# Biases put into PSUM by VectorE, four gathers by single rows, and layer one in products of 256 columns (DeepFM, 512 samples)

**Profile.** The page is one execution under the profiler, slowest core; times in us unless marked ns, Lnnn a source line. Parts: engine busy times, 40 slices in busy tenths (PEclk is TensorE's granted clock), DMA queues, the critical chain, the costliest instruction groups (busy, mean ns, idle before and its releaser), DMA issues.

```text
span 140.0 us, 8895 instructions
## 1 busy us (share of the span) xinstructions
PE 112.3 (80%) x3712; PEld 97.0 (69%) x3712; DVE 62.1 (44%) x344; ACT 16.3 (12%) x82; POOL 95.9 (68%) x105
## 2 busy tenths in 40 slices
PE   0000096299999998989999998899999999999892
PEld 0000094188898897878788977777898979788772
DVE  1511206011638372817283727263646373636361
ACT  0000050002020202020202020202020202020201
POOL 0777877778777787777877778777787777877100
PEclk9999999856999999999999999999999999999999
DMA  0889789521111111111111111111111111111000
GB/s 6 197 295 391 217 268 374 152 26 15 20 19 21 22 20 19 13 17 20 22 19 23 17 19 20 15 16 18 22 19 20 16 18 22 20 21 17 9 5 7
DMA packets 7510, 8.67 MB, mean 62 GB/s; under 512 B 3327, under 2 KB 5584, under 8 KB 7469
## 3 DMA queue, kind: packets, MB, share of 16 engines
q10 hardware_dynamic: 3049, 6.23, 13.4%
q0 software_dynamic: 3232, 1.71, 10.5%
q1 hardware_dynamic: 1188, 0.15, 0.8%
HBM read 8.08 MB, written 0.00 MB: 58 GB/s over the span
## 4 chain that ended last, share of the span: by engine, by line
PE 75%; DMA 10%; ACTq 9%; issue 4%; DVE 1%; ACT 0%; DVEq 0%
PE ps L343 37%; PE ps L361 21%; DMA w_sb<-w 9%; PE ps L375 7%; PE ps L351 4%; ACTq L178 3%; PE ps L368 3%; ACTq L427 2%; DMA slot<-slots 2%; ACTq L172 1%; PE ps_row L395 1%; PE ps_row L392 1%; PE ps_row L389 1%; ACTq L423 0%; PE ps L382 0%
## 5 line engine op out<-in xcount | busy, mean ns | idle before, releaser
L201 POOL DMA_INDIRECT quad_rows<-table,row_id x93 | 88.0, 946 | 28.4 <-issue 28.4
L343 PE MATMUL ps<-w_sb,x_t 128*32 128x128 f32 (+1 forms) x1792 | 66.6, 283 | 19.0 <-DVE x_t L257 17.4
L343 PEld LDWEIGHTS ps<-w_sb,x_t 128*32 128x32 f32 (+1 forms) x1792 | 51.0, 113 | 24.2 <-issue 23.5
L361 PE MATMUL ps<-w_sb,h_t 128*32 128x128 f32 x1024 | 33.9, 278 | 5.2 <-DMA w_sb<-w 4.3
L361 PEld LDWEIGHTS ps<-w_sb,h_t 128*32 128x32 f32 x1024 | 29.2, 111 | 7.5 <-DMA w_sb<-w 4.8
L299 DVE TENSOR_SCALAR r<-ps 128x128 f32<-128x128 f32 x32 | 8.7, 272 | 25.9 <-PE ps L343 25.9
L257 DVE STREAM_TRANSPOSE x_t<-quad_rows 128x32 f32<-128x32 f32 x96 | 15.8, 188 | 7.6 <-DMA quad_rows<-table,row_id 6.6
L451 ACT ACTIVATE s_sq<-ps 32x32 f32<-32x32 f32 x16 | 3.0, 187 | 82.0 <-PE ps L382 82.0
L375 PE MATMUL ps<-w_sb,h_t 128*32 128x64 f32 x512 | 11.5, 228 | 0.7 <-DVE h_t L315 0.5
L320 DVE SCALAR_TENSOR_TENSOR r<-ps,out_weight 128x64 f32<-128x64 f32 x16 | 3.6, 224 | 18.9 <-PE ps L375 17.9
L201 POOL DMA_INDIRECT pair_rows<-table,row_id x8 | 7.7, 962 | 5.5 <-DVE row_id L233 3.4
(11 more groups left out here) (36 smaller groups left out, 50.4 us busy)
## 6 DMA issues: line engine op xcount, KB each, us to landing
quad_rows<-table SPq DMA_DIRECT2D x288, 0.1 KB
w_sb<-w ACTq DMA_DIRECT2D x7, 512.0 KB, 8.5
w_sb<-w ACTq DMA_DIRECT2D x2, 1024.0 KB
quad_rows<-table ACTq DMA_DIRECT2D x96, 0.1 KB
quad_rows<-table,row_id POOLq DMA_INDIRECT x93, 3.3
w_sb<-w ACTq DMA_DIRECT2D x1, 312.0 KB
pair_rows<-table,row_id POOLq DMA_INDIRECT x8, 5.8
slot<-slots SPq DMA_DIRECT2D x1, 87.0 KB, 2.4
```

Source lines behind the costliest of these rows:

```text
L201: pool.indirect_dma_start(out=dst, out_offset=None, in_=table, in_offset=bass.IndirectOffsetOnAxis(ap=row_id[:, at:at + 1], axis=0),).then ...
L343: mm = nc.tensor.matmul(in_quarter(l0_out[n % 2][half], j), x_t[0:rows_, k, cols[n]], quarter(w0_sb[0:rows_, k, :], j)[:, some], start=(i ...
L361: mm = nc.tensor.matmul(in_quarter(l1_out, j), h1_t[:, n, c, :], quarter(w1_sb[:, c, :], j), start=False, stop=(c == M1 - 1), skip_group_c ...
```

**Timings so far.**

| | us |
|---|---|
| median of 3 runs | 142.11 (141.32 to 142.8) |
| the profiled execution, its own time | 141.93 |
| span of that execution | 140.0 |
| PE (TensorE matmuls) busy | 112.3 (80%) |
| DVE (VectorE) busy | 62.1 (44%) |
| ACT (ScalarE) busy | 16.3 (12%) |
| POOL (GpSimd) busy | 95.9 (68%) |
| L343, layer one, PE busy, 1792 records | 66.6 |
| L351 and L368, bias products, PE busy | 7.1 and 5.1 |

**Computes.**

```python
F, V, D, DENSE, HID = 26, 12500, 32, 13, (1024, 512, 256)     # all float32
emb = emb_tables[f_idx, x_sparse]; lin = lin_tables[f_idx, x_sparse]
fm_logit = 0.5 * ((s * s).sum(-1) - (emb * emb).sum((1, 2)))  # s = emb.sum(axis=1)
h = concatenate([emb.reshape(512, 832), x_dense], axis=1)
h = relu(h @ W0 + b0); h = relu(h @ W1 + b1); h = relu(h @ W2 + b2)
return sigmoid(lin.sum(1) + fm_logit + (h @ Wout + bout)[:, 0])
```

**Modification.** Layer one's products take 256 weight columns, not 128, into one PSUM bank, for all blocks but the last, which keeps its two halves in two banks. VectorE copies the biases of layers two and three into PSUM ahead of the products, which are opened once with zeros. Four gathers, in place of three, go by single rows, 80 rows of each on the SyncE queue and 48 on ScalarE's, there 16 after each of the first twelve blocks; none is issued any longer ahead of the loads of W1. `logits(n - 1)` and its sigmoid move into block n, and the end of `sum_block` becomes `finish_part`, after `dnn`.

```diff
@@ -20,12 +20,11 @@
 BLOCKS = 16
 RING = 4
 QUARTERS = P // BLOCK
-BY_ROW = ((4, 7), (4, 11), (4, 15))
-LOADED = 8
+BY_ROW = ((4, 5), (4, 9), (4, 13), (4, 15))
+LOADED = 32
 BATCHES = len(BY_ROW) * P // LOADED
-ACT_WEIGHTS = range(16, 18)
-ACT_SINGLE = [range(18 + n, 19 + n) for n in range(10)]
-SP_BATCHES = (range(0, 16), range(28, 48))
+SP_ROWS = [(unit * P + a, n) for unit in range(4) for a, n in ((0, 32), (32, 32), (64, 16))]
+ACT_ROWS = {n: (n // 3 * P + 80 + n % 3 * 16, 16) for n in range(12)}
 
 
 def gather_order():
...
@@ -96,9 +95,8 @@
         part = sb("part", [P, BLOCKS])
         pair_part = sb("pair_part", [P, PAIRS])
         emb_sum = sb("emb_sum", [P, BATCH])
-        bias_row = sb("bias_row", [1, H2 + H3])
-        one_row = sb("one_row", [1, BLOCK])
-        out_weight = sb("out_weight", [P, H3 // QUARTERS])
+        spread = sb("spread", [P, (H3 + H2 + H3) // QUARTERS])
+        zero_row = sb("zero_row", [1, P])
         r1 = sb("r1", [P, BLOCKS, H1 // QUARTERS])
         r2 = sb("r2", [P, BLOCKS, H2 // QUARTERS])
         h1_t = sb("h1_t", [P, BLOCKS, M1, BLOCK])
...
@@ -155,9 +155,20 @@
         logit_done = sem("logit_done")
         probs_ready = sem("probs_ready")
 
-        l0_out = [[ps1[:, 2 * n + half, 0, 0:P] for half in range(2)] for n in range(2)]
+        l0_whole = [ps1[:, 2 * n, :, :].rearrange("p a b -> p (a b)")[:, 0:H1 // QUARTERS] for n in range(2)]
+        l0_halves = [ps1[:, 2 + half, 0, 0:P] for half in range(2)]
+
+        def l0_out(n):
+
+            if n == BLOCKS - 1:
+                return l0_halves
+            return [l0_whole[n % 2][:, half * P:(half + 1) * P] for half in range(2)]
+
         l1_out = ps2[:, 0, 0, 0:H2 // QUARTERS]
         l2_out = ps2[:, 1, 0, 0:H3 // QUARTERS]
+        out_weight = spread[:, 0:H3 // QUARTERS]
+        l1_bias = spread[:, H3 // QUARTERS:(H3 + H2) // QUARTERS]
+        l2_bias = spread[:, (H3 + H2) // QUARTERS:]
         s_out = ps3[0:BLOCK, 0, 0:D]
         row_out = ps_row[0:1, 0:BLOCK]
         cols = [slice(b * BLOCK, (b + 1) * BLOCK) for b in range(BLOCKS)]
@@ -166,26 +177,27 @@
 
         table_bytes = table.rearrange("a b -> (a b)").bitcast(U8)
 
-        def fetch_rows(queue, engine, batches):
+        def fetch_rows(queue, engine, first, count):
+            batch, at = divmod(first, LOADED)
             queue.wait_ge(first_bytes_ready, 1)
-            for batch in batches:
-                _, at = nc.values_load_multi_w_load_instructions(
-                    first_byte[batch:batch + 1, :], engines=[engine], min_val=0, max_val=(rows - 1) * ROW_BYTES,
-                    skip_runtime_bounds_check_because="VectorE has clamped these rows into the table")
-                for single, byte in enumerate(at, batch * LOADED):
-                    unit, p = divmod(single, P)
-                    q, b = BY_ROW[unit]
-                    queue.dma_start(quad_rows[p:p + 1, q, b, :].bitcast(U8),
-                                    table_bytes[bass.ds(byte, ROW_BYTES)].rearrange("(a b) -> a b", a=1)
-                                    ).then_inc(row_landed[unit], 16)
+            _, bytes_ = nc.values_load_multi_w_load_instructions(
+                first_byte[batch:batch + 1, at:at + count], engines=[engine], min_val=0,
+                max_val=(rows - 1) * ROW_BYTES,
+                skip_runtime_bounds_check_because="VectorE has clamped these rows into the table")
+            for single, byte in enumerate(bytes_, first):
+                unit, p = divmod(single, P)
+                q, b = BY_ROW[unit]
+                queue.dma_start(quad_rows[p:p + 1, q, b, :].bitcast(U8),
+                                table_bytes[bass.ds(byte, ROW_BYTES)].rearrange("(a b) -> a b", a=1)
+                                ).then_inc(row_landed[unit], 16)
 
         @block.sync
         def _(sp):
             sp.dma_start(slot[:, :, 0:FIRST], slots[:, :, 0:FIRST]).then_inc(slot_loaded[0], 16)
             sp.dma_start(single_slot[:], single_slots).then_inc(single_slot_loaded, 16)
             sp.dma_start(slot[:, :, FIRST:GATHERS], slots[:, :, FIRST:GATHERS]).then_inc(slot_loaded[1], 16)
-            for batches in SP_BATCHES:
-                fetch_rows(sp, mybir.EngineType.SP, batches)
+            for first, count in SP_ROWS:
+                fetch_rows(sp, mybir.EngineType.SP, first, count)
 
             whole = out.rearrange("(a b) -> a b", a=1)
             last = (BLOCKS - 1) * BLOCK
@@ -218,6 +230,7 @@
         def _(dve):
             nc.vector.memset(warm[:], 0.0).then_inc(warm_set, 1)
             nc.vector.memset(weight[:], 0.5).then_inc(weight_set, 1)
+            nc.vector.memset(zero_row[:], 0.0).then_inc(zero_row_set, 1)
 
             def row_ids(piece, some):
                 raw, row0 = slot[:, 0, some], slot[:, 1, some]
@@ -245,7 +258,6 @@
                                            ).then_inc(first_bytes_ready, 1)
             row_ids(1, slice(FIRST, GATHERS))
             nc.vector.memset(s_sq[:], 0.0).then_inc(zeroed, 1)
-            nc.vector.memset(one_row[:], 1.0).then_inc(one_set, 1)
 
             def turn_quads(n, quads):
                 for q in quads:
@@ -258,8 +270,6 @@
                                         ).then_inc(x_ready[n], 1)
 
             def sum_block(n):
-                half, pair = n % 2, n // 2
-                rows_ = slice(half * PAIR, (half + 1) * PAIR)
                 dve.wait_ge(x_ready[n], SLICES)
                 nc.vector.tensor_reduce(emb_sum[:, cols[n]],
                                         x_t[:, 0:QUADS, cols[n]].rearrange("p q b -> p b q"),
@@ -269,6 +279,10 @@
                 dve.wait_ge(emb_step, n + 1)
                 nc.vector.tensor_tensor(emb_sum[0:PAIR, cols[n]], emb_sum[0:PAIR, cols[n]],
                                         x_t[0:PAIR, TAIL_SLICE, cols[n]], ALU.add).then_inc(emb_ready, 1)
+
+            def finish_part(n):
+                half, pair = n % 2, n // 2
+                rows_ = slice(half * PAIR, (half + 1) * PAIR)
                 dve.wait_ge(lin_ready, n + 1)
                 dve.wait_ge(squares_ready, n + 1)
                 nc.vector.scalar_tensor_tensor(part[:, n:n + 1], quad_sq[:, n:n + 1], -0.5, quad_lin[:, n:n + 1],
@@ -291,12 +305,15 @@
 
             turn_pair(0)
             turn_quads(0, range(QUADS))
-            dve.wait_ge(out_weight_loaded, 16)
+            dve.wait_ge(spread_loaded, 16)
+            dve.wait_ge(opened, 2)
+            nc.vector.tensor_copy(l1_out, l1_bias).then_inc(l1_biased, 1)
+            nc.vector.tensor_copy(l2_out, l2_bias).then_inc(l2_biased, 1)
             for n in range(BLOCKS):
                 more = n + 1 < BLOCKS
                 for part_ in range(2):
                     dve.wait_ge(l0_done, 2 * n + part_ + 1)
-                    nc.vector.tensor_scalar(r1[:, n, part_ * P:(part_ + 1) * P], l0_out[n % 2][part_], 0.0, None,
+                    nc.vector.tensor_scalar(r1[:, n, part_ * P:(part_ + 1) * P], l0_out(n)[part_], 0.0, None,
                                             ALU.max).then_inc(r1_ready, 1)
                     dve.wait_ge(r1_ready, 2 * n + part_ + 1)
                     nc.vector.transpose(h1_t[:, n, part_ * M1 // 2:(part_ + 1) * M1 // 2, :],
@@ -315,10 +332,15 @@
                 nc.vector.transpose(h2_t[:, n], r2[:, n, :].rearrange("p (c i) -> p c i", i=BLOCK)
                                     ).then_inc(h2_t_ready, 1)
                 if more:
+                    nc.vector.tensor_copy(l1_out, l1_bias).then_inc(l1_biased, 1)
                     turn_quads(n + 1, [2])
                 dve.wait_ge(l2_done, n + 1)
-                nc.vector.scalar_tensor_tensor(r3[:, n, :], l2_out, 0.0, out_weight[:], ALU.max, ALU.mult,
+                nc.vector.scalar_tensor_tensor(r3[:, n, :], l2_out, 0.0, out_weight, ALU.max, ALU.mult,
                                                accum_out=dnn[:, n:n + 1]).then_inc(dnn_ready, 1)
+                if more:
+                    dve.wait_ge(dnn_ready, n + 1)
+                    nc.vector.tensor_copy(l2_out, l2_bias).then_inc(l2_biased, 1)
+                finish_part(n)
                 if more:
                     turn_quads(n + 1, [3, 4, 5])
 
@@ -337,21 +359,35 @@
                     if n == 0:
                         pe.wait_ge(w0_loaded[k], 16)
                     pe.wait_ge(x_ready[n], i + 1)
+                    if n < BLOCKS - 1:
+                        for j in range(QUARTERS):
+                            mm = nc.tensor.matmul(in_quarter(l0_whole[n % 2], j), x_t[0:rows_, k, cols[n]],
+                                                  quarter(w0_sb[0:rows_, k, :], j),
+                                                  start=(i == 0), stop=(i == SLICES - 1), skip_group_check=True)
+                        if i == SLICES - 1:
+                            mm.then_inc(l0_done, 2)
+                        continue
                     for half in range(2):
                         some = slice(half * M1 // 2, (half + 1) * M1 // 2)
```

(70 more changed lines are left out.)

**Estimate beforehand.** The prediction took the last gather to set the end, once TensorE catches up: 142.1 - 1.25 (one gather fewer) - 0.6 (TensorE's backlog) + 0.35 (longer tail) = 140.6 us, 8 times in 10 between 139.0 and 142.0.

**Outcome.** Change in run time: +2.2%.

The changed kernel takes 145.14 us (median of 4 runs, 144.69 to 145.73) beside 142.46 us before: a ratio of 1.0218, 95% interval 1.0137 to 1.0299. It is slower.

The account below looks back on a forecast made before the run.

Parts of the forecast that it names:

- ScalarE's 16 row issues fit beside its other work: ScalarE, each block: 16 single-row issues fit, as its results are asked for half a block later; no time counted.
- a clock that falls by pauses: TensorE, pausing each block for tiles, loses its clock, tail slow too: about 144 us; slower by over 1% given 0.14.
- The last tile is there at about 131.1 us: End of the gathers: last tile landed at about 131.1 us, before about 132.4, and this sets the end.
- the saving of one gather (1.25 us): GpSimd's gather stream: one gather fewer makes the last one 1.25 us earlier.
- The bias products off TensorE, 0.59 us a block, make it catch up: TensorE, each block: 0.35 + 0.24 us less, some 9 us in all; it catches the gathers in the second half.
- Products of 256 columns stream the same columns, so I count nothing: Layer one on TensorE: wider products stream the same columns, so no time was counted for them.
- TensorE's backlog of 0.6 us at the end: Last block's layer one, first half: 0.6 us of TensorE's lag goes, ending at about 131.8 us, before 133.6.
- The tail, 0.35 us longer by estimate: Last block's end, 6.4 us: two part operations and two logit products now follow layer three's last VectorE operation, adding 0.35 us.

**Why the prediction was wrong.**

The prediction was 140.6 us, faster by a little over 1%; measured were 145.14 us, 2.2% slower. In what follows a block's "ReLU" is the first ReLU behind its layer one, and its period is the time from one block's ReLU to the next.

- **"ScalarE's 16 row issues fit beside its other work": right for ScalarE, wrong for the DMA, and the step that cost most.** A gather's tile may be used only with the last of 16 semaphore increments. With 16 rows a block on ScalarE's queue, beside SyncE's rows, this increment came up to 3 us behind the other fifteen. TensorE waited for tiles of blocks 10 and 11 and then ran at the lower clock from 105 to 112 us (granted 0.53): blocks 11 and 12 took 19.1 us, before 13.1. With the rows as before the delay and that stretch were gone. The prediction named this way to slower, a clock that falls by pauses, but it had the pauses come from a TensorE that outran the gathers. Here they came from gathers that landed late, and the loss was over after two blocks; the tail ran at full speed.
- **"The last tile is there at about 131.1 us": wrong.** The sum took the saving of one gather (1.25 us) and left out what takes its place. The last gather did come earlier: it landed at 130.2 us, before at 132.0. But SyncE's queue issues single rows to the very end, and the change gives it 320 of them, not 288. The last one was issued at 133.2 us and there at 134.4 us, before at 130.0 and 131.3. In the changed kernel itself this was not yet the wait that came last, as VectorE reached the tile only at 135.2 us. With VectorE's transposes moved ahead it was: VectorE waited 3.62 us for the row, and the last block's layer one ended at 135.6 us, 2 us later than in the kernel before. So no saving on TensorE could have made the kernel with these rows faster than the one before. When 16 of those rows were then moved to ScalarE's queue, and nothing else, the ratio to the kernel before went from 1.0236 to 1.0079. Of the 3.1 us between the two profiled spans 1.9 us lie ahead of the last block's ReLU and 1.2 us behind it, where with the wait for the row its layer two ran at the lower clock, and without that wait at the full one.
- **The bias products off TensorE, 0.59 us a block, make it catch up: the saving was real and was given back.** TensorE's matmuls were busy 105.3 us instead of 112.3, but the period from block 2 to 8 was 7.16 us, before 6.91. Over these six blocks TensorE waited 5.2 us for transposes that stood behind the bias copy and the part operations on VectorE (up to 1.1 us a block), and some 0.4 us a block for layer one's result in `h_t`. Before, its waits in these blocks were 1.4 us in all, none of them for VectorE. With the rows as before (three gathers by rows, 8 a block on ScalarE's queue), the transposes moved ahead brought the period from 7.08 to 6.41 us and the time from 143.91 to 142.48 us; the halves of layer one put back instead brought 6.88 us and 142.39 us. The prediction counted what left TensorE and not what was put into VectorE's order ahead of what TensorE waits for.
- **"Products of 256 columns stream the same columns, so I count nothing": right for the stream** (1.94 us for four slices beside 1.96), wrong for the wait they make. The two halves of layer one end together, so nothing of the first is ready ahead of the second. Halves put back took the wait for `h_t` from 2.5 to 1.3 us over six blocks. The rest is there with halves too and was not there before; that the bias product, which stood in this place, had filled it is likely, and no run shows it.
- **TensorE's backlog of 0.6 us at the end: not to be had.** Even with rows as before, transposes first and the part operations early, the last block's layer one ended at 133.44 us, before at 133.62 us. There block 14's last tile, not block 15's, sets the end: it was taken at about 126.4 us, and a whole turn of the loop follows, 6.1 us from its ReLU to the next. That kernel is level with the one before (0.9999, interval 0.9952 to 1.0045), with biases in PSUM and 256 columns in it. Nor does a fourth gather by rows bring this tile earlier: with the rows shared evenly between the queues its gather was issued 1.1 us earlier, was under way for 5.04 us instead of 3.77, and landed 0.1 us later.
- **The tail, 0.35 us longer by estimate: right in kind, too small.** It was 7.1 us, not 6.4. With the last block's part operations put early it was 6.6 us.

The main cause of the measured outcome is the fourth gather by single rows, by way of late tiles, together with VectorE's order behind it. In the profiled executions the changed kernel was 2.2 us ahead up to block 10, lost 6.0 us at blocks 11 and 12 to late tiles and the lower clock, won 0.7 us back by block 15 and lost 0.8 us in the tail: 3.9 us in all, the difference of the spans. Neither part can be had back alone. With the transposes first, the rows as changed cost 145.72 us and the rows as before 142.48 us; with the rows as before, VectorE's order as changed costs 143.91 us and the transposes first 142.48 us. Undoing one alone leaves 1.0176 or 1.0236, undoing both 1.006.

Three things stay open. How the 2.7 us of the changed kernel split between the rows and VectorE's order is not settled by the times, since the intervals of the changed kernel and of the one with rows as before overlap. The rows were put back with all that belongs to them, SyncE's loads of 8 addresses and the 16 rows ahead of W1's load too, and that cost the lead of 2.9 us that W1's earlier load had given; three gathers by rows with this lead kept were not tried. And which of the two queues' paces makes the increment late was not tried apart: in the changed kernel it was 0.8 us late in the last gathers, mostly with SyncE's queue alone, but also in early ones with both.

Why one increment of 16 is late is an inference. The Trainium skill says in "DMA: Bandwidth & Descriptors", section "Why a DMA increments its semaphore by 16 and not by 1", that for a gather of GpSimd's kind all 16 DMA engines add one to the count, and that a transfer issued by SyncE or ScalarE can run on fewer of them, down to one. The trace agrees as far as it goes: every single row left one packet of 132 bytes, and of a gather's 16 increments (issues 65 to 79) 15 came by 2.55 us and the last at 5.5. That all single rows of both queues meet on that one engine would explain it; no run here shows an engine by name.

**What to carry to other kernels.**

Before a gather is replaced by single-row DMAs, work out when the queue that issues them is through with the last one, and when that lands; compare that with the need of the last block, as for any engine. Work that moves to an idle engine must be placed behind what the busy engine waits for next, or its duration comes back as a wait: here 0.70 us of VectorE's work ahead of the transposes cost 0.67 us a block. When a bound is near in several streams, find the second and third before counting what the first one gives.

**What the runs showed that was not expected.**

- The DMAs of single rows slow the gathers although the DMA share is 0.15: per gather only one increment of 16 is late, by 0.8 to 3 us behind the fifteenth with 16 rows a block on ScalarE's queue and by 0.8 us at most with 8 (medians of 5 to 11 gathers, in the changed kernel and the one before).
- In the changed kernel the granted clock fell to 1.2 GHz (from 2.4) at 105 us. In the 8 us before, TensorE was busy for 5.50 us and paused five times, for 0.9 us at most. Two stretches of it:

```profile
97.00:105.00 8.00, 5.50 (x148) 3.29 (x144) 3.98 (x23) 1.03 (x6) 6.06 (x7) 0.99 0.18 16
105.00:112.00 7.00, 6.63 (x96) 4.71 (x97) 3.00 (x14) 0.46 (x2) 5.28 (x6) 0.53 0.13 16
```

The columns are the stretch, its length, the busy us of PE, PEld, DVE, ACT and POOL, then the granted clock, the DMA share and GB/s.
